# A recommendation tower on one core: where the picked tables are loaded, how their low parts are made, and three picks in float32

**Trace summary.** One profiled execution on the slowest core, in us unless ns is written; L12 is line 12 of the kernel. 1 busy time (PEld: TensorE's weight loads), 2 busy tenths in 40 slices (PEclk: granted clock), 3 DMA queues, 4 the chain that ended last, 5 costly groups with the idle time before them and its releaser, 6 DMA issues.

```text
span 365.0 us, 13605 instructions
## 1 busy us (share of the span) xinstructions
PE 337.3 (92%) x6141; PEld 305.9 (84%) x6141; DVE 230.5 (63%) x208; ACT 171.2 (47%) x295; POOL 261.2 (72%) x278
## 2 busy tenths in 40 slices
PE   0855699999999999999999999999999999998987
PEld 0755699999899899989899899989899899966776
DVE  4799899889285665939385675939475675611103
ACT  3243155545543645445443554445444544554622
POOL 5777777777777777777777777777777777777700
PEclk9999899999999999999999999999999999999999
DMA  6989542433333333323333333323323331121100
GB/s 179 289 271 300 156 99 84 119 100 102 81 81 90 88 91 83 90 79 98 89 81 85 90 95 76 95 80 89 97 81 83 89 98 54 56 58 54 53 18 2
DMA packets 25693, 36.53 MB, mean 100 GB/s; under 512 B 8682, under 2 KB 19571, under 8 KB 25636
## 3 DMA queue, kind: packets, MB, share of 16 engines
q0 software_dynamic: 8768, 17.97, 18.7%
q1 hardware_dynamic: 16292, 16.53, 16.6%
q10 hardware_dynamic: 576, 1.16, 1.0%
HBM read 35.63 MB, written 0.01 MB: 98 GB/s over the span
## 4 chain that ended last, share of the span: by engine, by line
PE 78%; DVE 7%; issue 5%; POOL 4%; DMA 4%; ACT 1%; SPq 1%; DVEq 0%
PE pick L622 19%; PE pick L623 18%; PE layer L702 16%; PE dots L639 11%; PE turned L602 8%; DVE onehot L529 4%; POOL rows L266 4%; DMA ids_of<-in_picked_ids 2%; PE pick L702 1%; PE layer L664 1%; DMA rows<-in_tbl,index 1%; DVE lo L538 1%; ACT pickedT L372 1%; DVE pairs L546 1%; ACT eT L359 0%
## 5 line engine op out<-in xcount | busy, mean ns | idle before, releaser
L266 POOL DMA_INDIRECT rows<-in_tbl,index x272 | 259.1, 952 | 85.2 <-issue 80.5
L529 DVE TENSOR_TENSOR onehot<-ids_of,numbers 128x1024 fp32r<-128x1024 int32 (+1 forms) x158 | 192.9, 1263 | 91.7 <-PE pick L623 86.1
L622 PE MATMUL pick<-onehot,hi 128*128 128x256 f32 x662 | 173.1, 299 | 21.3 <-DVE lo L538 10.6
L623 PE MATMUL pick<-onehot,lo 128*128 128x256 f32 x662 | 165.6, 287 | 0.0
L622 PEld LDWEIGHTS pick<-onehot,hi 128*128 128x128 f32 x662 | 129.4, 195 | 25.3 <-issue 13.2
L623 PEld LDWEIGHTS pick<-onehot,lo 128*128 128x128 f32 x662 | 130.0, 196 | 0.2
L359 ACT COPY eT<-turned 128x512 f32<-128x512 f32 (+2 forms) x75 | 46.6, 621 | 51.0 <-PE turned L602 50.8
L639 PEld LDWEIGHTS dots<-eT 128*27 128x27 f32 x4096 | 43.3, 104 | 16.4 <-issue 6.8
L372 ACT COPY pickedT<-pick 128x256 f32<-128x256 f32 x79 | 29.4, 373 | 58.6 <-PE pick L623 58.5
L639 PE MATMUL dots<-eT 128*27 128x27 f32 x4096 | 51.8, 192 | 3.2 <-issue 1.5
L602 PE MATMUL turned<-ident,rows 128*128 128x128 f32 x257 | 43.3, 284 | 0.4 <-DMA rows<-in_tbl,index 0.4
(11 more groups left out here) (65 smaller groups left out, 104.3 us busy)
## 6 DMA issues: line engine op xcount, KB each, us to landing
ids_of<-in_picked_ids SPq DMA_DIRECT2D x79, 128.0 KB
rows<-in_tbl,index POOLq DMA_INDIRECT x272, 2.6
eT<-in_picked SPq DMA_DIRECT2D x4, 512.0 KB, 6.4
pickedT<-in_picked ACTq DMA_DIRECT2D x2, 512.0 KB, 5.5
pickedT<-in_picked SPq DMA_DIRECT2D x2, 512.0 KB, 7.4
w1s<-in_w SPq DMA_DIRECT2D x1, 768.0 KB
pickedT<-in_picked SPq DMA_DIRECT2D x1, 640.0 KB, 3.9
zT<-in_picked SPq DMA_DIRECT2D x1, 640.0 KB, 6.9
```

The lines of the kernel that those rows point to most:

```text
L266: pool.indirect_dma_start(rows[:, n % 2, a, :], None, all_tables[f], bass.IndirectOffsetOnAxis(ap=index[:, n, f:f + 1].bitcast(U32), axis= ...
L529: nc.vector.tensor_tensor(onehot[:, i % RING, 0:n, :], ids_of[:, at % ID_SLOTS, :].unsqueeze(1).to_broadcast([128, n, UNIT]), numbers[:, c ...
L622: nc.tensor.matmul(bank[:, 0:UNIT], hi[:, part], onehot[:, i % RING, c, :], start=first, stop=False)
L623: op = nc.tensor.matmul(bank[:, 0:UNIT], lo[:, part], onehot[:, i % RING, c, :], start=False, stop=last)
```

**Old kernel.**

| what | value |
|---|---|
| time, median of 3 runs | 367.58 us (366.69 to 368.36) |
| time of the profiled execution | 366.86 us |
| its span in the profile | 365.0 us |
| busy: PE, POOL, DVE, ACT | 337.3, 261.2, 230.5, 171.2 us |
| first transpose of gathered rows starts on PE | 45.88 us |
| gathers on POOL (L266) | 272 in the records, mean 952 ns |
| one-hots on DVE (L529) | 158, mean 1263 ns |
| matmuls of picks with high and low parts (L622, L623) | 662 each, mean 299 and 287 ns |

**Computes.**

```python
e = jnp.stack([tbl_0[ids[:, 0]], tbl_1[ids[:, 1]], ..., tbl_26[ids[:, 26]]], axis=1)
...
dot = jnp.einsum('bnd,bmd->bnm', e, e)
idx = [i * 27 + j for j in range(1, 27) for i in range(j)]
z = dot.reshape(2048, 27 * 27)[:, idx]
h = jnp.concatenate([z, dense_ctx], axis=1)
h = jnp.maximum(h @ W_top1 + b_top1, 0.0)
h = jnp.maximum(h @ W_top2 + b_top2, 0.0)
y = h @ W_top3
```

**Patch.** Each table is loaded to the place where its low part will lie (`raw` is a second name of the memory of `lo`), so that a load waits for no low part, and the low part is written over it. All but the first table's low part are made in pieces of 512 columns: ACT copies the high part back to a bank of PSUM (`stage_high`), and DVE subtracts that from the table. Tables 5, 6 and 7 are not split before their first pick: it is one float32 matmul for each chunk. Their high parts are made along with the others, and their low parts are made by DVE in the time of tiles 0 and 1. The first nine picks go in the order 0, 1, 5, 2, 3, 6, 4, 8, 7, and the tables are loaded in that order. The last table's low part is made right before its own one-hots, and the loads of zeros and dense numbers no longer wait for it.

```diff
--- before.py
+++ after.py
@@ -23,16 +23,21 @@
 ALL = sum(CHUNKS)
 
 
-PICKS = [(u, k) for u in range(UNITS) for k in range(NP) if k < NP - 1 or u in LAST_IN]
+
+UNSPLIT = (5, 6, 7)
+FIRST_ORDER = [0, 1, 5, 2, 3, 6, 4, 8, 7]
+TABLE_ORDER = FIRST_ORDER + [NP - 1]
+
+PICKS = [(0, k) for k in FIRST_ORDER] + [(u, k) for u in range(1, UNITS) for k in range(NP)]
 BUNCHES = 2
 BUNCH = max(CHUNKS) // BUNCHES
 BUNCHES_IN_ALL = BUNCHES * len(PICKS)
 FIRST_PICK = [sum(1 for v, _ in PICKS if v < u) for u in range(UNITS + 1)]
 RING = 3
 ID_SLOTS = 4
-RAW = 4
-
-LAST_SPLIT_AT = 30
+
+PIECE = 512
+HIGH_ORDER = [0, 1, 2, 3, 4, 8, 5, 6, 7, NP - 1]
 
 SLOTS = 10
 SKIPPED = 5
@@ -40,6 +45,28 @@
 RUNS = 4
 RUN = HALF * 2 // RUNS
 SLOTS_BEFORE_LAST_RUN = 6
+
+
+def pieces():
+
+    found, had, turn = {}, {}, 0
+    for k in HIGH_ORDER[1:]:
+
+        banks = (1, 2) if k in UNSPLIT or k == NP - 1 else (0, 1, 2)
+        for i in range(-(-CHUNKS[k] * 128 // PIECE)):
+            bank = banks[turn % len(banks)]
+            found[k, i] = len(found), bank, had.get(bank)
+            had[bank] = found[k, i][0]
+            turn += 1
+    return found
+
+
+PIECES = pieces()
+
+
+def pieces_until(k):
+
+    return max(PIECES[t, i][0] for t, i in PIECES if t == k) + 1
 
 
 def bunches_in(n):
@@ -147,6 +174,9 @@
         ids_of = sb("ids_of", [128, ID_SLOTS, UNIT], I32)
         rows = sb("rows", [128, 2, NG + 1, DIM])
         hi = sb("hi", [128, ALL * DIM], F32R)
+
+        with nc.sbuf_tensor("raw", [128, ALL * DIM], F32) as raw:
+            pass
         lo = sb("lo", [128, ALL * DIM], F32R)
         onehot = sb("onehot", [128, RING, BUNCH, UNIT], F32R)
         pickedT = sb("pickedT", [128, 2, NP, UNIT])
@@ -176,7 +206,8 @@
         weights_loaded = sem("weights_loaded")
         table_loaded = [sem(f"table_loaded{k}") for k in range(NP)]
         ids_loaded = [sem(f"ids_loaded{k}") for k in range(ID_SLOTS)]
-        hi_split, lo_split = sem("hi_split"), sem("lo_split")
+        hi_split, hi_staged = sem("hi_split"), sem("hi_staged")
+        first_split, lo_piece = sem("first_split"), sem("lo_piece")
         dots_cleared = sem("dots_cleared")
         turned_filled, turned_copied = sem("turned_filled"), sem("turned_copied")
         onehot_ready, onehot_used = sem("onehot_ready"), sem("onehot_used")
@@ -194,14 +225,13 @@
         last_y_copied = sem("last_y_copied")
         y_stored = [sem(f"y_stored{k}") for k in range(2)]
 
-        raw_halves = [pickedT[:, 1, :, :].rearrange("p f b -> p (f b)"), eT[:, 1, :, :].rearrange("p b f -> p (b f)")]
-
-        def raw_of(k):
-
-            if k == NP - 1:
-                return zT[:, :, :].rearrange("p a b -> p (a b)")[:, 0:CHUNKS[k] * DIM]
-            half, at = raw_halves[k % RAW // 2], k % 2 * max(CHUNKS) * DIM
-            return half[:, at:at + CHUNKS[k] * DIM]
+
+        staged = [turned, layer[0], layer[1]]
+
+        def piece_of(k, i):
+
+            at, n = FIRST[k] * DIM + i * PIECE, min(PIECE, CHUNKS[k] * DIM - i * PIECE)
+            return slice(at, at + n), staged[PIECES[k, i][1]][:, 0:n]
 
         def chunks_of(k):
             return slice(FIRST[k] * DIM, (FIRST[k] + CHUNKS[k]) * DIM)
@@ -303,15 +333,14 @@
             load_ids(0)
             load_ids(1)
             sp.dma_start(index[:, 1, :], by_tile[:, 1, :]).then_inc(index_loaded[1], 16)
-            for k in range(2, NP):
-                if k < ID_SLOTS:
-                    load_ids(k)
-                elif k > ID_SLOTS:
-                    load_ids(k - 1)
-                if RAW <= k < NP - 1:
-                    sp.wait_ge(lo_split, k - RAW + 1)
-                sp.dma_start(raw_of(k), picked_tables[k]).then_inc(table_loaded[k], 16)
-                if k == RAW - 1:
+            for i in range(2, NP):
+                if i < ID_SLOTS:
+                    load_ids(i)
+                elif i > ID_SLOTS:
+                    load_ids(i - 1)
+                k = TABLE_ORDER[i]
+                sp.dma_start(raw[:, chunks_of(k)], picked_tables[k]).then_inc(table_loaded[k], 16)
+                if i == ID_SLOTS:
                     sp.dma_start(index[:, 2:TILES, :], by_tile[:, 2:TILES, :]).then_inc(index_loaded[2], 16)
             load_ids(NP - 1)
             sp.dma_start(w1s[:, :, :], w1.rearrange("(a r) n -> r a n", a=PARTS)).then_inc(weights_loaded, 16)
@@ -319,14 +348,12 @@
             sp.dma_start(w3s[:, :], w3).then_inc(weights_loaded, 16)
             sp.dma_start(b1s[:, :], b1).then_inc(weights_loaded, 16)
             sp.dma_start(b2s[:, :], b2).then_inc(weights_loaded, 16)
+            for part in range(1, PARTS):
+                r = PART_ROWS[part]
+                sp.dma_start(zT[r:128, part, :], zeros_in[0:128 - r, :]).then_inc(weights_loaded, 16)
+            load_dense(0)
+            load_dense(1)
             for i in range(NP, len(PICKS)):
-                if BUNCHES * (i - ID_SLOTS + 1) == LAST_SPLIT_AT - BUNCHES:
-                    sp.wait_ge(lo_split, NP)
-                    for part in range(1, PARTS):
-                        r = PART_ROWS[part]
-                        sp.dma_start(zT[r:128, part, :], zeros_in[0:128 - r, :]).then_inc(weights_loaded, 16)
-                    load_dense(0)
-                    load_dense(1)
                 load_ids(i)
                 u, k = PICKS[i]
                 if k == NP // 2 and u >= 3:
@@ -341,19 +368,26 @@
         @block.scalar
         def _(act):
             act.dma_start(row_of[:, :], row_of_in).then_inc(row_of_loaded, 16)
-            act.dma_start(raw_of(0), picked_tables[0]).then_inc(table_loaded[0], 16)
-            act.dma_start(raw_of(1), picked_tables[1]).then_inc(table_loaded[1], 16)
+            for k in TABLE_ORDER[0:2]:
+                act.dma_start(raw[:, chunks_of(k)], picked_tables[k]).then_inc(table_loaded[k], 16)
             act.dma_start(ident[:, :], ident_in).then_inc(ident_loaded, 16)
 
             def split_high(k):
                 act.wait_ge(table_loaded[k], 16)
-                nc.scalar.copy(hi[:, chunks_of(k)], raw_of(k)).then_inc(hi_split, 1)
+                nc.scalar.copy(hi[:, chunks_of(k)], raw[:, chunks_of(k)]).then_inc(hi_split, 1)
+
+            def stage_high(k, *which):
+                for i in which:
+                    number, _, had_it = PIECES[k, i]
+                    columns, to = piece_of(k, i)
+                    act.wait_ge(hi_split, HIGH_ORDER.index(k) + 1)
+                    if had_it is not None:
+                        act.wait_ge(lo_piece, had_it + 1)
+                    nc.scalar.copy(to, hi[:, columns].bitcast(F32)).then_inc(hi_staged, 1)
 
             def copy_turned(n, j):
                 if j == 0 and n >= 2:
                     act.wait_ge(dots_filled, RUNS * (n - 1))
-                if j == 0 and n == 1:
-                    act.wait_ge(lo_split, NP - 1)
                 act.wait_ge(turned_filled, NB * n + j + 1)
                 a, fs = bank_of(n, j)
                 nc.scalar.copy(eT[:, n % 2, :, a:a + fs],
@@ -397,8 +431,6 @@
                 act.wait_ge(zturn_filled, n + 1)
                 if n >= ZT_TILES:
                     act.wait_ge(layer_filled, MLP * (n // 2 - 2) + H1C)
-                if n == 0:
-                    act.wait_ge(lo_split, NP)
                 at = n % ZT_TILES * TILE
                 nc.scalar.copy(zT[0:PAIRS, :, at:at + TILE],
                                pairs_bank(n)[0:PAIRS, 0:PARTS * TILE].rearrange("p (a b) -> p a b", a=PARTS))\
@@ -424,10 +456,30 @@
             nc.scalar.copy(numbers[:, 0:ALL], row_of[:, :]).then_inc(numbers_ready, 1)
             split_high(0)
             split_high(1)
-            for k in range(FIRST_PICK[1]):
-                if k + 2 < NP:
-                    split_high(k + 2)
-                copy_picks(BUNCHES)
+            stage_high(1, 0, 1)
+            copy_picks(BUNCHES)
+            split_high(2)
+            stage_high(2, 0, 1)
+            copy_picks(BUNCHES)
+            split_high(3)
+            stage_high(3, 0, 1)
+            copy_picks(BUNCHES)
+            copy_picks(BUNCHES)
+            split_high(4)
+            stage_high(4, 0, 1)
+            copy_picks(BUNCHES)
+            split_high(8)
+            copy_picks(BUNCHES)
+            stage_high(8, 0, 1, 2)
+            copy_picks(BUNCHES)
+            split_high(5)
+            stage_high(5, 0)
+            split_high(6)
+            copy_picks(BUNCHES)
+            split_high(7)
+            copy_picks(BUNCHES)
+            stage_high(5, 1)
+            split_high(NP - 1)
             for j in range(NB):
                 copy_turned(0, j)
                 copy_picks(bunches_in(0)[2 * j])
@@ -439,9 +491,13 @@
             for n in range(1, TILES - 2):
                 u, b = n // 2 - 1, bunches_in(n)
                 copy_turned(n, 0)
+                if n == 1:
+                    stage_high(6, 0, 1)
                 copy_picks(b[0])
                 copy_picks(b[1])
                 copy_turned(n, 1)
+                if n == 1:
```

(51 more changed lines are left out.)

**Effect.** Change in run time: -0.41%.

| | before | after |
|---|---|---|
| median of 22 runs each, side by side | 367.24 us | 365.66 us (364.62 to 367.55) |
| ratio to before | | 0.9959 (95%: 0.9945 to 0.9972) |
| profiled execution, its span | 366.86, 365.0 us | 366.35, 364.4 us |

A forecast was written before the change was run, and what follows sets the result against it. The prediction took GpSimd and TensorE to bound the kernel almost evenly, with the end hanging on GpSimd. Only GpSimd's 1.7 us of shorter holds counted: 367.6 - 1.7 = 365.9 us, range 363.8 to 368.3.

The forecast's parts named there:

- The end hangs on GpSimd, and TensorE is close behind: Whole kernel: two engines bound it almost evenly; GpSimd waits for TensorE only 2.1 us, TensorE for gathered rows 0.4 us.
- only wait longer: Until tile 14's last rows land at 329.02 us, an earlier TensorE only waits longer; behind it nothing changes.
- What the holds are worth, 1.7 us: GpSimd's gathers: 1.9 us of holds gone, less some 0.2 for the first low part, gains 1.7 us.
- The three holds that were to go, 1.9 us: Gathers beginning at 13.08, 17.61 and 40.16 us, beside SBUF-only low parts, took together 1.9 us longer than the mean.
- was to cost 0.2 us at its new place: The first low part, still without a PSUM operand, may take some 0.2 us of GpSimd's gain at its new place.
- end with the low part: Three early gathers begun during a two-SBUF-operand subtraction last until it ends: 1.74, 1.72 and 1.30 us, against 0.95 mean.
- TensorE gains 6 to 8 us at the start: First nine picks: three low parts less (3.4 us) and less waiting, 6 to 8 us estimated, despite three slower float32 picks.
- loses about 4 again: In tile 1's time VectorE, nearly full, gets the three low parts back, about 4 us with ScalarE's copies to PSUM.
- most of the 2 to 4 us left becomes waiting for rows: TensorE's net gain of 2 to 4 us mostly turns into waiting for gathered rows before 329 us.

**Why the prediction was right on the time, and where its steps missed.**

**The main cause.** GpSimd's row gathers are held up while VectorE subtracts two SBUF operands, and GpSimd's unbroken row of gathers sets when the last tiles can begin. The change takes one of the two operands from PSUM, and the holds go, all but one. In the profile before, four early gathers took 1.13, 1.74, 1.72 and 1.30 us instead of 0.94; after, one took 1.87 and none of the others over 1.1. GpSimd's last gather began 1.04 us earlier, and the kernel became 1.5 us faster (1.0 to 2.0). With the low parts subtracted from SBUF again, and nothing else undone, 2.4 us of holds stood in the trace and 1.1 of the 1.5 us were lost (367.09 us, ratio 0.9990; its interval, 0.9968 to 1.0012, just overlaps that of the change). Compared at a like mean clock of 0.995 it is 0.85 of 1.8 us. So the operand accounts for between half and three quarters of the gain; what gave the rest is not shown. The float32 picks did not: with the PSUM operand kept and all tables split ahead of their picks, the gain stayed (365.54 us).

The section "Who interferes with whom" of the Trainium skill's page "SBUF — State Buffer" says that a VectorE instruction with two SBUF inputs contends with a GpSimd instruction that reads SBUF, and that one with at most one SBUF input, outside VectorE's 2-port modes, does not. The traces agree: 1.87 us for a gather beside a low part from SBUF, 0.95 us beside one from PSUM.

**The end hangs on GpSimd, and TensorE is close behind: right for the kernel before, not after.** With three gathers (3.75 us) taken off GpSimd, the kernel before gained 1.35 us (0.55 to 2.2) and the change 0.14 us by the median. In the trace of the first GpSimd's last gather came only 1.7 us earlier, as other gathers were held longer, and TensorE no longer waited for rows. So before, GpSimd had some 1.4 us to give until TensorE set the end, and the change used up about that much. Now the two are about even, and an earlier TensorE does not only wait longer, as the prediction said: with 32 matmuls left out on TensorE the change took 364.49 us, and with those and three gathers left out together 362.03 us, far less than with either alone.

**What the holds are worth, 1.7 us: the term of the sum was mis-sized.** The three holds that were to go, 1.9 us, went, and so did two that were not counted, 0.19 us beside the first low part at its old place and 0.15 beside the last table's. But the first low part, which still has two SBUF operands, was to cost 0.2 us at its new place and cost 0.9: a gather began 0.16 us behind it, at 8.11 us, and was held almost for its whole length. A held gather also does not end with the low part, as the prediction said; it needs another 0.8 us behind it (low part 7.95 to 9.17, gather until 9.98; before, 13.08 to 14.30, gather until 15.12). GpSimd was 1.4 us ahead by 60 us and, as 0.3 us of that was lost again bit by bit, 1.04 us at its last gather, and not 1.7.

That the time still came out near the forecast, 365.66 against 365.9 us, is in part luck, for the size of a hold hangs on where a gather happens to begin. The first low part cost 0, 0.08, 0.25, 0.74 and 0.75 us in the profiles of the five kernels that start as the change does, and the kernel before with three gathers fewer shows 3.9 us of holds where the profile that the forecast used has 2.3. Besides, the rows of tile 14 landed 1.4 us earlier, more than their gather was.

**TensorE gains 6 to 8 us at the start, loses about 4 again, and most of the 2 to 4 us left becomes waiting for rows: wrong.** It began tile 0 4.6 us earlier, but was only 0.3 us ahead at the end of tile 0's dot products and 0.5 to 1.2 us from tile 2 on, and its wait for rows stayed at 0.3 us. The late splits of the three tables explain less than half of that loss: with all nine tables split ahead of their picks, tile 0 began 4.0 us earlier than before and 2.4 of these were gone at the end of its dot products as well. That kernel came to tile 2 another 1.35 us ahead of the change. So the float32 picks did not bring the early start; each kept TensorE busy for 3.7 us, where a pick with high and low part at the same clock takes about 2. What then remains of the change at the start is the order (a low part ahead of its table's one-hots, not behind them) and the loads that wait for nothing; these two were not tried apart.

**What the prediction left out: TensorE's clock.** In 46 executions of the kernel before the mean granted clock was 1.000 or 0.995; six of the change's 22 had 0.991 and took 367.03 us, against 365.71 us at 0.995. Three kernels that differ from the change in one thing (low parts from SBUF, three gathers fewer, 32 matmuls fewer) have a profile with that mean. In each the second fall lies at 70 to 76 us, behind waits of 0.9 and 0.8 us of TensorE for one-hots and for packed pairs, in the time in which the late splits are made. The change's own profile has the same waits without the fall, so they allow it and do not force it. That the late splits cause it is argued, not shown; the kernel without them had 0.991 or less in two of twelve executions, and in the one with a profile the fall came behind a wait for rows.

**What to carry to other kernels.**

While GpSimd gathers without a pause, count a VectorE operation on two SBUF operands as time that GpSimd may lose, and put one operand in PSUM where ScalarE has the time for the copy. How much it loses hangs on where the gathers begin, so one trace gives one draw of it (2.3 and 3.9 us in two traces here). When a wait that should tell two chains apart is as small as 0.4 us, the chains are nearly even: a gain on one is worth only what the other stands behind it, so relieve both before judging either. And compare executions of like granted clock when the effect is under 1%.

**What was not expected of the hardware.**

- Which of the two is held turns on their starts, within some hundredths of a microsecond. The gather that began 0.04 us behind a low part (33.39 us, in the kernel before with three gathers fewer) was held until 0.82 us behind its end and took 2.00 us. One that began 0.02 us behind a low part still took 0.94 us, and the low part took 1.28 instead of 1.22 us (timeline of the kernel before):

```profile
32.40 1.28 DVE L538 TENSOR_TENSOR lo<-eT,hi 128x1024 fp32r<-128x1024 f32 x1
32.42 0.94 POOL L266 DMA_INDIRECT rows<-in_tbl,index  x1 [0.30 <-issue]
```

- An operand in PSUM costs VectorE nothing here: 512 columns took 680 ns with it and 686 ns with both in SBUF.
- In one profile, with all tables split early, a wait of TensorE for rows of 1.2 us, with another 0.9 us for ScalarE's copy, was followed by a fall of the granted clock to 1.2 GHz and 2.4 us more between two tiles than in the change. That execution took 367.4 us, the ten at a mean clock of 0.995 took 365.33 on average: a lead that ends in a wait may be worth less than none.
